# Counts turned onto partitions by VectorE squares of 32, bias added to x in batches of six blocks, in place of TensorE

## The edit

The counts of a block are read from the ring by four VectorE transposes, each on 32 partitions, which put every square of 32 nodes onto its own 32 partitions in `counts`; the eight one-row TensorE transposes are gone. The two halves run between the one-hot matrices of groups 2 and 3 of an iteration, and the arithmetic on the counts reads and writes SBUF in place of PSUM. The product that added the bias to each block is gone as well: VectorE adds a bias that was loaded onto all rows to `x_all`, six blocks in one instruction, in the first nine iterations that finish a block. ScalarE clears the ring's counts two groups later. At the end the four transposes run one after another before the counts are inverted; the four last blocks keep their count transposes on TensorE.

```diff
--- before.py
+++ after.py
@@ -55,6 +55,8 @@
 FLAT = 4.5
 PLACES = 8
 HOT_LEAD = 2
+SQUARE = 32
+BIAS_BLOCKS = 6
 
 
 def start_of(t):
@@ -180,7 +182,8 @@
 
         ring = sb("ring", [P, 2, R, RINGW])
         blk = sb("blk", [P, R, BLK])
-        unflag = sb("unflag", [BLK, R])
+        counts = sb("counts", [P, R, SQUARE])
+        bias_rows = sb("bias_rows", [BLK, F])
         inv = sb("inv", [BLK, R])
         h_own = sb("h_own", [P, F])
         hT = sb("hT", [P, BLK])
@@ -239,8 +242,7 @@
 
         zp = pb("zp", [P, 512])
         own_part = fin[:, 0, 0:R // 2 * BLK].rearrange("p (r n) -> p r n", r=R // 2)
-        cntT = zp[0:BLK, P:P + R]
-        cnt1 = zp[0:BLK, P + R:P + 2 * R]
+        cntT, cnt1, unflag = (counts[0:BLK, :, k] for k in range(3))
         ownT = zp[:, 256:256 + BLK]
 
 
@@ -278,7 +280,7 @@
 
         fold_done, summed, slot_clear = sem("fold_done"), sem("summed"), sem("slot_clear")
         own_T, own_sb, own_part_made, blk_made = sem("own_T"), sem("own_sb"), sem("own_part_made"), sem("blk_made")
-        cnt_T, inv_step = sem("cnt_T"), sem("inv_step")
+        cnt_T, inv_step, bias_added = sem("cnt_T"), sem("inv_step"), sem("bias_added")
         z_low, z_root, z_high = sem("z_low"), sem("z_root"), sem("z_high")
         term_added, y_ready, stored = sem("term_added"), sem("y_ready"), sem("stored")
         tail_T, tail_hT_ready, tail_root, tail_root_added, tail_cnt_T, tail_inv_step = (
@@ -420,6 +422,7 @@
             sp.dma_start(w_sb[:, :, :], w.rearrange("r k n -> k r n")).then_inc(consts_in, 16)
             sp.dma_start(wr_sb[:, :], w_root).then_inc(consts_in, 16)
             sp.dma_start(bias_sb[:, :], bias.rearrange("(a n) -> a n", a=1)).then_inc(consts_in, 16)
+            sp.dma_start(bias_rows[:, :], bass.AP(bias.tensor, 0, [[0, BLK], [1, F]])).then_inc(consts_in, 16)
 
             sp.wait_ge(h_stored, H_STORES)
             for step, (dest, rows, done) in enumerate(((h_all, table, h_blocks_in), (x_all, x, x_blocks_in))):
@@ -697,6 +700,7 @@
                         own_to_sbuf(b)
                     if done is not None and q == 2:
                         clear(done, ring_slot(done), 0)
+                    if done is not None and q == 4:
                         clear(done, ring_slot(done), 1)
                     if part_at(i, q, 3, 2) is not None:
                         words_to_sbuf(part_at(i, q, 3, 2))
@@ -1102,16 +1106,38 @@
                     dve.wait_ge(own_part_made, 2 * b + half + 1)
                     nc.vector.tensor_tensor(blk[:, rs, :], ring[:, 0, rs, slot], own_part, ALU.add).then_inc(blk_made, 1)
 
+            def turn_counts(b):
+
+                at = PRE + (b % RING) * BLK
+
+                def square(k):
+                    def step():
+                        rows = slice(k * SQUARE, (k + 1) * SQUARE)
+                        turned = nc.vector.transpose(counts[rows, :, :], ring[rows, 1, :, at + rows.start:at + rows.stop])
+                        if k == P // SQUARE - 1:
+                            turned.then_inc(cnt_T, 1)
+                    return step
+
+                return [square(k) for k in range(P // SQUARE)]
+
+            def add_bias(c):
+                blocks = slice(c * BIAS_BLOCKS, (c + 1) * BIAS_BLOCKS)
+                if c == 0:
+                    dve.wait_ge(x_blocks_in, 16 * (LOADS * (len(BLK_CUTS) - 1) + 1))
+                    dve.wait_ge(consts_in, 64)
+                nc.vector.tensor_tensor(x_all[0:BLK, blocks, :], x_all[0:BLK, blocks, :],
+                                        bias_rows[:, :].unsqueeze(1).to_broadcast([BLK, BIAS_BLOCKS, F]),
+                                        ALU.add).then_inc(bias_added, 1)
+
             def inverse_counts(b):
                 def without_flag():
-                    dve.wait_ge(z_root, b + 1)
-                    dve.wait_ge(own_sb, min(b + 2, ENDB))
-                    nc.vector.tensor_scalar(unflag[:, :], cntT, LOOP_FLAG / 2, 1.0 - LOOP_FLAG, ALU.is_ge,
+                    dve.wait_ge(cnt_T, b + 1)
+                    nc.vector.tensor_scalar(unflag, cntT, LOOP_FLAG / 2, 1.0 - LOOP_FLAG, ALU.is_ge,
                                             ALU.mult).then_inc(inv_step, 1)
 
                 def at_least_one():
                     dve.wait_ge(inv_step, INV_STEPS * b + 1)
-                    nc.vector.scalar_tensor_tensor(out=cnt1, in0=cntT, scalar=1.0, in1=unflag[:, :],
+                    nc.vector.scalar_tensor_tensor(out=cnt1, in0=cntT, scalar=1.0, in1=unflag,
                                                    op0=ALU.max, op1=ALU.add).then_inc(inv_step, 1)
 
                 def inverse():
@@ -1130,9 +1156,10 @@
                     def step():
                         done = y_ready if k == ADDS - 1 else term_added
                         if k == 0:
-                            if static(b):
-                                dve.wait_ge(x_blocks_in, 16 * (LOADS * (len(BLK_CUTS) - 1) + 1))
+                            if b % BIAS_BLOCKS == 0:
+                                dve.wait_ge(bias_added, b // BIAS_BLOCKS + 1)
                             dve.wait_ge(z_root, b + 1)
+                            dve.wait_ge(own_sb, min(b + 2, ENDB))
                             nc.vector.tensor_tensor(x_b, zp[0:BLK, 0:F], x_b, ALU.add).then_inc(done, 1)
                             return
                         r = k - 1
@@ -1158,6 +1185,8 @@
                     between = []
                     if q == 1 and done is not None and not static(done):
                         between = add_terms(done - 1, range(R // 2 + 1, ADDS))
+                    if q in (2, 3) and done is not None:
+                        between = turn_counts(done)[2 * (q - 2):2 * (q - 1)]
                     if q == 4 and done is not None:
                         between = inverse_counts(done) + add_terms(done, range(0, R // 2 + 1))
                     onehots(g + HOT_LEAD, between)
@@ -1182,6 +1211,8 @@
                         finish_sums(b, min(i * GROUPS, GALL) if isinstance(i, int) else i * GROUPS)
                     if q == 0 and done is not None:
                         make_block(done)
+                    if q == 3 and done is not None and done * BIAS_BLOCKS < BLOCKS:
+                        add_bias(done)
                     if part_at(i, q, 0, 0) is not None:
                         run_ends(part_at(i, q, 0, 0))
                     if part_at(i, q, 0, 2) is not None:
@@ -1283,6 +1314,7 @@
             def add_tail_roots():
                 x_tail = x_all[0:BLK, TAILB[0]:, :].rearrange("p b f -> p (b f)")
                 dve.wait_ge(tail_root, 1)
+                dve.wait_ge(bias_added, BLOCKS // BIAS_BLOCKS)
                 nc.vector.tensor_tensor(x_tail, tail_roots, x_tail, ALU.add).then_inc(tail_root_added, 1)
 
             def parts_ready():
@@ -1388,7 +1420,7 @@
                 finish_sums(b0, EARLY)
                 finish_sums(b1, EARLY)
                 onehots(EARLY + 2 + HOT_LEAD, [])
-                in_turn(inverse_counts(b0 - 1) + add_terms(b0 - 1, range(0, ADDS)))
+                in_turn(turn_counts(b0 - 1) + inverse_counts(b0 - 1) + add_terms(b0 - 1, range(0, ADDS)))
                 make_last_half(b0, 0)
                 last_inverses(0, b0, 2)
                 make_last_half(b0, 1)
@@ -1570,14 +1602,9 @@
 
                 if static(b):
                     pe.wait_ge(h_blocks_in, 16 * (LOADS * (len(BLK_CUTS) - 1) + 1))
+                else:
+                    pe.wait_ge(own_part_made, 2 * b)
                 nc.tensor.transpose(ownT, h_all[0:BLK, b, :], ident[0:BLK, 0:BLK]).then_inc(own_T, 1)
-
-            def count_transposes(b):
-                at = PRE + (b % RING) * BLK
-                pe.wait_ge(own_part_made, 2 * b + 2)
-                for r in range(R):
-                    last = nc.tensor.transpose(cntT[:, r:r + 1], ring[0:1, 1, r, at:at + BLK], ident[0:1, 0:1])
-                last.then_inc(cnt_T, 1)
 
             def relations(b, r0, r1, done):
 
@@ -1598,7 +1625,7 @@
 
             def root_of(b):
                 pe.wait_ge(own_sb, b + 1)
-                root(BLK, True).then_inc(z_root, 1)
+                nc.tensor.matmul(zp[0:BLK, 0:F], hT[:, :], wr_sb[:, :], start=True, stop=True).then_inc(z_root, 1)
 
             def iteration(i):
                 b, done = block_of(i, LAG), block_of(i, LAG + 1)
@@ -1618,9 +1645,8 @@
                         count_laps()
                     if static(i, 2) and q == 0:
                         pe.wait_ge(at_ready, 1)
-                        pe.wait_ge(consts_in, 48)
+                        pe.wait_ge(consts_in, 64)
                     if q == 0 and done is not None:
-                        count_transposes(done)
                         own_transpose(b)
                         root_of(done)
                         relations(done, 0, R // 2, z_low)
@@ -1654,8 +1680,7 @@
                 pe.wait_ge(group_added, (STATICS - 1) * GROUPS - 1)
                 for k, b in enumerate(TAILB):
```

(5 more changed lines are left out.)

## The program it belongs to

```python
h = jnp.maximum(_layernorm(x, axis=-1), 0.0)
x_j = h[src]
out = h @ W_root + bias
for r in range(8):
    m = (edge_type == r).astype(h.dtype)
    msg = x_j @ W[r] * m[:, None]
    agg = segment_sum(msg, dst, num_segments=n)
    cnt = segment_sum(m, dst, num_segments=n)
    out = out + agg / jnp.maximum(cnt, 1.0)[:, None]
return x + out
```

## The kernel as it stood

| what | value |
|---|---|
| median of 3 runs | 1027.86 us (1027.08 to 1028.91) |
| the profiled execution, its own time | 1027.66 us |
| its span in the profile | 1025.9 us |
| GpSimd (POOL) busy | 765.0 us, 75% |
| TensorE (PE) busy | 775.3 us, 76% |
| VectorE (DVE) busy | 706.5 us, 69% |
| ScalarE (ACT) busy | 414.4 us, 40% |
| chain that ended last, by engine | POOL 59%, issue 20%, PE 10%, DVE 5%, DMA 2%, ACT 1% |

### Its profile

How to read it: one execution, slowest core, us unless ns; L and a number is a source line. 1 busy time by engine, 2 the same in 40 slices (tenths; PEclk the granted TensorE clock), 3 DMA queues, 4 the chain that set the end, 5 groups by cost and what they waited for, 6 DMA issues and landing times.

```text
span 1025.9 us, 15031 instructions
## 1 busy us (share of the span) xinstructions
PE 775.3 (76%) x4342; PEld 635.4 (62%) x4342; DVE 706.5 (69%) x2309; ACT 414.4 (40%) x821; POOL 765.0 (75%) x814
## 2 busy tenths in 40 slices
PE   0488786887878777877878778778778687787787
PEld 0377675665666656756656657566567565665676
DVE  7799968778776666575675665765755756657676
ACT  8885252342342432433423424325234234243242
POOL 7777777777777777777777777777777777777773
PEclk9997667676676676676676766766766767667679
DMA  9593222222222222222222222222222222222221
GB/s 287 173 235 78 56 58 54 57 57 55 57 57 55 59 54 59 54 56 58 54 58 56 57 56 57 54 60 54 57 57 56 57 57 56 57 56 55 58 57 37
DMA packets 51752, 71.42 MB, mean 70 GB/s; under 512 B 13987, under 2 KB 36806, under 8 KB 51670
## 3 DMA queue, kind: packets, MB, share of 16 engines
q0 software_dynamic: 25632, 52.55, 19.7%
q1 hardware_dynamic: 26038, 17.90, 6.6%
HBM read 63.99 MB, written 6.40 MB: 69 GB/s over the span
## 4 chain that ended last, share of the span: by engine, by line
POOL 59%; issue 20%; PE 10%; DVE 5%; DMA 2%; ACT 1%; DVEq 0%; POOLq 0%
POOL hg L541 59%; PE acc L1559 3%; PE fin L1590 3%; DMA hg<-h_table,src_i 2%; DVE onehot L1048 1%; DVE ring L1062 1%; PE zp L1579 1%; PE zp L1597 1%; PE fin L1679 1%; PE acc L1563 1%; PE acc L1566 0%; DVE blk L1306 0%; PE zp L1596 0%; DVE blk L1309 0%; DVE fin L1097 0%
## 5 line engine op out<-in xcount | busy, mean ns | idle before, releaser
L541 POOL DMA_INDIRECT hg<-h_table,src_i x777 | 740.2, 953 | 238.8 <-issue 234.2
L1559 PE MATMUL acc<-onehot,hg 128*128 128x96 f32 (+1 forms) x1602 | 413.3, 370 | 202.3 <-DMA hg<-h_table,src_i 177.6
L1559 PEld LDWEIGHTS acc<-onehot,hg 128*128 128x128 f32 x1602 | 322.6, 250 | 283.3 <-issue 228.6
L1062 DVE TENSOR_TENSOR ring<-ring,acc 128x512 f32 x267 | 181.9, 681 | 247.7 <-PE acc L1566 246.3
L664 ACT ACTIVATE hT<-zp 128x116 f32<-128x116 f32 x50 | 13.4, 267 | 526.1 <-PE zp L1597 526.1
L1563 PE MATMUL acc<-onehot,ones_bf 128*128 128x96 bf16 (+1 forms) x801 | 205.3, 256 | 0.0
L1048 DVE TENSOR_SCALAR onehot<-iota,key_f 128x96 f32<-128x96 f32 (+1 forms) x801 | 197.5, 293 | 10.9 <-issue 2.4
L1590 PE MATMUL fin<-w_sb,blk 128*116 128x128 f32 x800 | 175.3, 391 | 0.0
L1590 PEld LDWEIGHTS fin<-w_sb,blk 128*116 128x116 f32 x800 | 157.6, 282 | 12.1 <-issue 11.9
L654 ACT ACTIVATE loop_far<-iota,loop_key 96x256 f32<-96x256 f32 x267 | 134.0, 502 | 36.7 <-PE acc L1566 24.1
L1146 DVE SCALAR_TENSOR_TENSOR x_all<-fin,inv,x_all 116x128 f32<-116x128 f32 x400 | 138.9, 347 | 14.4 <-PE fin L1590 0.7
(11 more groups left out here) (152 smaller groups left out, 373.8 us busy)
## 6 DMA issues: line engine op xcount, KB each, us to landing
hg<-h_table,src_i POOLq DMA_INDIRECT x777, 2.5
out<-x_all SPq DMA_DIRECT2D x53, 58.0 KB
x_all<-in_x SPq DMA_DIRECT2D x7, 384.0 KB, 6.1
h_table<-h_all SPq DMA_DIRECT2D x7, 384.0 KB
h_all<-h_table SPq DMA_DIRECT2D x5, 504.0 KB
x_all<-in_x SPq DMA_DIRECT2D x5, 504.0 KB
w_sb<-in_L_gnn_W SPq DMA_DIRECT2D x1, 512.0 KB
h_all<-h_table SPq DMA_DIRECT2D x1, 448.0 KB
```

Source lines behind the costliest of these rows:

```text
L541: nc.gpsimd.indirect_dma_start(out=hg[:, slot_of(t), :], out_offset=None, in_=x if g < XG else table, in_offset=bass.IndirectOffsetOnAxis( ...
L1062: nc.vector.tensor_tensor(ring[:, :, :, at], ring[:, :, :, at], acc[:, q, :, :].rearrange("p a (r n) -> p a r n", r=R), ALU.add).then_inc( ...
L1559: nc.tensor.matmul(both[:, 0, :, a:e], hg[:, slot, :], hot.rearrange("p (r n) -> p r n", r=R), start=(j == 0), stop=(j == n - 1), skip_gro ...
```

## Expected

The prediction took GpSimd's gathers to bound the kernel up to about 983 us, then a TensorE and VectorE chain. It summed 1027.86 + 0.7 (end) + 0.5 (gathers) to about 1029.0 us, range 1026.3 to 1032.5 us.

## Measured

The kernel needs nearly the same time, 0.45% more.

| kernel | median | runs |
|---|---|---|
| before | 1028.25 us (1027.08 to 1029.79) | 8 |
| changed | 1032.84 us (1032.26 to 1034.70) | 8 |

The ratio is 1.0045, with a 95% interval of 1.0034 to 1.0056: the change makes the kernel 4.6 us slower. The profiled execution of the changed kernel took 1031.09 us, with a span of 1029.4 us, 3.5 us more than the span before. It was faster than each of the eight timed runs (1032.26 us and more), so differences between the two profiles add up to 3.5 us and not to 4.6.

What follows compares the result with a forecast made beforehand.

Steps and rivals of the forecast that it cites:

- What bounds the kernel: First gather to about 983 us: GpSimd's 777 gathers take about 973 us; TensorE and VectorE changes there never reach the end.
- The transposes do not slow gathers: Loop: VectorE transposes read one SBUF operand and cost gathers nothing; 200 gathers at 0.05 us, 10 us, was held unlikely.
- The price of the operations: VectorE: a transpose takes 0.43 us, 1.7 us for a block's four; each of nine bias adds takes about 1.0 us.
- The bias adds' hold on the gathers: Loop: nine adds with two SBUF operands slow overlapping gathers by 0.05 to 0.2 us each, about +0.5 us.
- VectorE's series at the end: Last 40 us: 1.7 us of transposes in series, partly filling waits of 0.26, 0.45 and 0.20 us; +0.7 us.
- The other side, TensorE sets the end and its 1.6 us come off: Tail: lighter TensorE load also shortens matmuls, giving about 1025.5 us; faster by over 0.2% had chance 0.13.
- The two terms of 0.5 and 0.7 us: Bias adds slowing GpSimd's gathers, about +0.5 us, and VectorE's serial transposes in the last 40 us, +0.7 us.

## Looking back

### Why the prediction was wrong

The measured cause: moving the work made the kernel 4.6 us slower (1028.25 to 1032.84 us), about 2.6 us because the nine bias adds, with both operands in SBUF, hold up GpSimd's gathers, and about 1.8 us because the four transposes of the block after the loop stand in series on VectorE. With the bias read from PSUM and that block's counts turned by TensorE, the loop otherwise unchanged, the kernel took 1026.75 us against 1026.91 before.

- **What bounds the kernel: right.** The prediction said that GpSimd's gathers set the time up to about 983 us, and that nothing gained or lost on TensorE and VectorE there reaches the end. TensorE lost 65 us of busy time and VectorE gained 110, and with the two costs gone the ratio was 0.9997 (0.9988 to 1.0007).
- **The transposes do not slow gathers: right.** 143 gathers of the changed kernel overlap a transpose; their median is 0.944 us, and three take over 0.98. A transpose reads one SBUF operand.
- **The price of the operations: right.** A transpose was priced at 0.43 us and took 0.435; a bias add at 1.0 us and took 0.95.
- **The bias adds' hold on the gathers: right in kind, five times too small.** The prediction took 0.05 to 0.2 us for each of nine adds, 0.5 us in all, from one row of the kernel before in which an operation of 0.43 us had cost a gather 0.2 us. The failed step is that this loss was carried over to an add of twice the length. The delay is no fixed amount: it grows with what is left of the VectorE operation when the gather comes. A gather that came 0.19 us into an add of 0.95 us lost 0.64 us (0.76 us of the add were left), one that came 0.71 us into it lost 0.12 (0.24 us left), and one that had begun 0.54 us before the add lost nothing. In sum 2.5 us in the profile, and 2.6 us between the medians of two kernels that differ only in where the adds read the bias (1029.38 us from SBUF, 1026.75 from PSUM, the end's counts on TensorE in both). The trace of the kernel before already had this price. In the prediction's own row 0.34 us of the operation were left when the gather came, and it lost 0.20; in the rows below 0.43 us were left, and the gather took 1.24 in place of 0.94 us:

```profile
997.61 0.64 DVE L1309 TENSOR_TENSOR blk<-ring,blk 128x464 f32<-128x464 f32 x1
997.82 1.24 POOL L541 DMA_INDIRECT hg<-h_table,src_i  x1 [0.30 <-issue]
```

  Each of these losses is what was left less 0.12 to 0.14 us. An estimate from that: an add of 0.95 us can cost 0.83 us at most, gathers start every 1.25 us, and an add that falls anywhere among them costs 0.83 x 0.83 / 2 / 1.25 = 0.28 us on average, nine of them 2.5 us. This term was 2.1 us too small, more than half of the 3.8 us by which 1029.0 us missed.
- **VectorE's series at the end: right in kind, too small.** The prediction set 1.7 us of transposes against waits of 0.26, 0.45 and 0.20 us that they would fill, and came to +0.7 us. Where the transposes were the only difference (the bias from PSUM in both), they cost 2.0 us in the profiles (29.07 against 27.07 us from VectorE's add of the loop's last group to its add of the very last group) and 1.8 us in the medians (1028.58 against 1026.75). The subtraction was the wrong step. The wait of 0.26 us is VectorE's own, behind its ring add, and stays in every profile. The waits of 0.45 and 0.20 us were for TensorE's products, and these go away anyhow once TensorE is relieved of the bias product: without the transposes VectorE did the stretch in 4.6 us, against 5.0 before. So the transposes fill nothing and add their full length; against the kernel before, only the 0.4 us (5.0 less 4.6) that TensorE's lighter load gives back come off. Over the way to the very last group the cost against the kernel before was 1.4 us where the bias was on TensorE or in PSUM (29.06 and 29.07 against 27.65), and 2.2 us in the changed kernel. In the medians the kernel with the bias from PSUM, which has only this cost, is 1.7 us over the kernel before (1028.58 against 1026.91).
- **The other side, TensorE sets the end and its 1.6 us come off: did not happen.** TensorE was early and then waited 3.33 us for VectorE's next block. Only in the two kernels with the bias off TensorE and the end's counts on it was the way to the very last group shorter than before, by 0.6 us (27.07 and 27.08 against 27.65), and in the medians no gain is clear of the noise.

The range ended at 1032.5 us and the changed kernel took 1032.84. The two terms of 0.5 and 0.7 us were 2.6 and, counted against the kernel before, about 1.7.

The Trainium skill, SBUF — State Buffer, section "Who interferes with whom", says that a VectorE instruction with two SBUF inputs contends with a GpSimd instruction that reads SBUF, and that one with at most one SBUF input, outside the two-port modes, does not. This case's traces agree on both: 1.58 against 0.94 us beside adds that differ only in that operand. The same section says that whichever issues first holds the ports and the other blocks; that fits the gathers that began before an add and lost nothing, but no add waited for such a gather to end: the adds took their 0.95 us too, and one that began together with a gather 0.99 us. It also reports that a tensor-tensor operation was not seen to stall a DMA; here an add of two SBUF operands held GpSimd's issue of an indirect gather for 0.64 us, and the measurement decides.

### What to carry to other kernels

Where GpSimd's issue of indirect DMAs sets the pace, look at how many operands of every VectorE instruction lie in SBUF: a long instruction with two of them delays a gather that comes during it by nearly what is left of it (0.64 us of 0.76 here), and one operand in PSUM took that away at no cost here (0.95 us both ways). The 75 us taken off TensorE, which follows GpSimd here, were worth nothing in the loop, but the same move in the end's series of work cost its full length: put the code after the loop down separately, and count a wait as fillable only if what it waits for is not made earlier by the same change.

### What the runs showed of the hardware that was not expected

In the three profiles with VectorE's transposes at the end, TensorE's granted clock fell to the lower of its two levels (1.2 and 2.4 GHz; 0.50 in the profile) between 996 and 1004 us; in the three without, it stayed at the full one from 996 to 1013 us. The stretches 996 to 999 and 999 to 1003 us of the changed kernel (busy time and count of PE, PEld, DVE, ACT and POOL, then the granted clock, the DMA share and GB/s):

```profile
996.00:999.00 3.00, 0.23 (x1) 0.23 (x2) 2.82 (x8) 0.00 (x0) 2.39 (x3) 0.72 0.24 64
999.00:1003.00 4.00, 4.00 (x19) 3.80 (x20) 3.86 (x11) 1.34 (x5) 3.09 (x4) 0.50 0.27 69
```

and of the kernel with both repairs:

```profile
996.00:999.00 3.00, 2.65 (x23) 2.20 (x22) 2.96 (x8) 2.59 (x9) 2.35 (x3) 1.00 0.25 59
999.00:1003.00 4.00, 3.90 (x36) 3.70 (x35) 2.72 (x8) 0.62 (x3) 2.83 (x3) 1.00 0.20 50
```

The clock fell while TensorE waited 3.33 us for VectorE in the changed kernel, at the end of a wait of 2.87 us with the bias from PSUM, and just after one of only 0.82 us with the bias on TensorE. The 16 products behind the wait of 3.33 us took 3.99 us, and the same products in the kernel with both repairs 2.28 us. Before that, from 990 to 993 us, the changed kernel had more of the full clock than the kernel before (0.92 against 0.50), so the low clock also moved and did not only grow. From 996 us on the low level lasted about 6.8 us in the changed kernel, and 3.4 us both with the bias from PSUM and with the bias on TensorE. This may be the 0.8 us by which the way from the loop's last group to the very last one is longer in the changed kernel than in those two (29.83 against 29.07 and 29.06 us); no run changed the clock alone, so that part stays open.
